# The second norm's variance as one number per position, spread by GpSimd and TensorE

## The chip, the cores and the metric

The kernel runs on one core of a Trainium2 chip. The metric is the device time of one execution in microseconds; the median of three runs before is 4703.75 us. The core has TensorE (PE; its weight loads are listed as PEld), VectorE (DVE), ScalarE (ACT), GpSimd (POOL) and the queue of SyncE (SP), which issues the transfers.

## The reference, cut to what matters

```python
# x: (4, 512, 64, 64) fp32, channels second
p = _conv(out, Wproj, 1)                  # out: the attention's result
mu = p.mean(axis=(0, 2, 3), keepdims=True)
var = p.var(axis=(0, 2, 3), keepdims=True)
p = (p - mu) * jax.lax.rsqrt(var + EPS)
p = p * bn_gamma[None, :, None, None] + bn_beta[None, :, None, None]
y = x + p
yt = y.transpose(0, 2, 3, 1)
mu2 = yt.mean(axis=-1, keepdims=True)     # over the 512 channels of a position
var2 = yt.var(axis=-1, keepdims=True)
yt = (yt - mu2) * jax.lax.rsqrt(var2 + EPS) * ln_gamma + ln_beta
return yt.transpose(0, 3, 1, 2)
```

What comes ahead of it (three convolutions, attention with 8 heads, a softmax) is untouched by the change.

## The kernel before

The program has three stages, one after the other: `keys_and_values`, `attention` and `norms`. Attention leaves the projected result in a scratch tensor `p_scr` in HBM and the statistics of the first norm in `stats`. Only `norms` is edited.

`norms` works on 32 chunks (4 images, 8 chunks each) of 512 positions. A tile of a chunk has the channels on the 128 partitions, four channel blocks (CT = 4) and 512 positions (CH = 512): 128x2048 fp32, 1 MiB. For each chunk the engines do this:

- SP loads `p_in` and `x_in` (four slots each) and stores `o` (two slots).
- ScalarE forms `bn` = a * p + b (L995, four instructions of 128x512).
- GpSimd adds `y` = x + bn (L1026).
- TensorE forms `mean_ps` by multiplying with `mean_w`, a 128x128 matrix filled with 1/512 (L1039, four matmuls, accumulated over the channel blocks). Each column of the result holds the mean of a position, repeated on all 128 partitions. An fp32 matmul is two instructions in the profile.
- VectorE subtracts: `d` = y - mean (L1082). ScalarE squares it: `sq` (L1006). TensorE sums the squares in the same way: `var_ps` (L1046), again repeated on all partitions.
- ScalarE takes the root, `dev` (L1001, 128x512), VectorE the reciprocal, `ln` (L1072, 128x512), and the product `z` = d * ln (L1075). ScalarE applies the last scale and bias: `o` (L1011).

The order is written out by hand as a software pipeline. Each engine runs `step(s)` for s = 0, 1, 2 and so on; in step s it works on several chunks: ScalarE does bn of chunk s, dev of s-3, sq of s-2, o of s-4, in that order; GpSimd y of s; TensorE mean of s-1, var of s-2; VectorE ln and z of s-3, then d of s-1; SP the loads of s+2, then the store of s-4. Semaphores hold an engine until its inputs are ready and its buffers (two for most tiles, four for `d`) are free. Each engine and queue takes its instructions in the order in which they are written.

Of the kernel before, what the change touches and what calls it, by code (L numbers as in the profile page):

```python
# [5 lines left out]
ALU = mybir.AluOpType  # L6
# [6 lines left out]
P = 128  # L13
# [20 lines left out]
def conv_attention(nc, x, wq, wk, wv, bias, wp, bn_gamma, bn_beta, ln_gamma, ln_beta, out):  # L34

    B, C, H, W = x.shape
    CT = C // P
    DK = C // NH
    NR = H * W // RS
    CH = 512
    NCH = H * W // CH
    MT = NR // P
    ROWS = CH // W
    assert NCH == MT and CH // RS == P and DK * 2 == P  # L50

    k_scr = nc.dram_tensor("k_scr", (B, NH, 2, DK, NR), F32, kind="Internal").ap()
    v_scr = nc.dram_tensor("v_scr", (B, CT, P, MT, 2, P), F16, kind="Internal").ap()
    f_scr = nc.dram_tensor("f_scr", (B, P, CT), F32, kind="Internal").ap()
    p_scr = nc.dram_tensor("p_scr", (B * NCH, CT, P, CH), F32, kind="Internal").ap()

    x_chunks = x.rearrange("b (ct p) (t r) w -> b t p ct (r w)", p=P, r=ROWS)
    out_chunks = out.rearrange("b (ct p) (t r) w -> b t p ct (r w)", p=P, r=ROWS)  # L60

    with ExitStack() as whole:
        ident = whole.enter_context(nc.sbuf_tensor("ident", [P, P], F32))
        stats = whole.enter_context(nc.sbuf_tensor("stats", [P, CT, B * NCH, 6], F32))
        keys_and_values(nc, x_chunks, wk, wv, ident, k_scr, v_scr, f_scr, B, C, CT, MT, CH, W)
        attention(nc, x_chunks, wq, wp, bias, ident, stats, k_scr, v_scr, f_scr, p_scr,
                  B, C, CT, NR, MT, CH, NCH, DK)
        norms(nc, x_chunks, out_chunks, p_scr, stats, bn_gamma, bn_beta, ln_gamma, ln_beta,
              B, C, CT, CH, NCH)


# [813 lines left out]
                    chunk(c)  # L885


def norms(nc, x_chunks, out_chunks, p_scr, stats, bn_gamma, bn_beta, ln_gamma, ln_beta,
          B, C, CT, CH, NCH):


# [2 lines left out]
    with ExitStack() as ctx:  # L894
        def sb(name, shape, dt=F32):
            return ctx.enter_context(nc.sbuf_tensor(name, shape, dt))

        def sem(name):
            return ctx.enter_context(nc.semaphore(name))
# [13 lines left out]
        y = sb("y", [P, 2, CT, CH])  # L913
        d = sb("d", [P, 4, CT, CH])
        sq = sb("sq", [P, 2, CT, CH])
        dev = sb("dev", [P, 2, CH])
        ln = sb("ln", [P, 2, CH])
        z = sb("z", [P, 2, CT, CH])
        o = sb("o", [P, 2, CT, CH])
        mean_ps = [ctx.enter_context(nc.psum_tensor(f"mean_ps{i}", [P, CH], F32)) for i in range(2)]  # L920
        var_ps = [ctx.enter_context(nc.psum_tensor(f"var_ps{i}", [P, CH], F32)) for i in range(2)]

        vecs_landed = sem("vecs_landed")
        w_done = sem("mean_w_done")
# [9 lines left out]
        var_done = sem("var_done")  # L934
        dev_done = sem("dev_done")
        ln_done = sem("ln_done")
        z_done = sem("z_done")
        o_done = sem("o3_done")
        stored = [sem(f"stored{i}") for i in range(2)]
# [15 lines left out]
        with nc.Block() as block:  # L955

            @block.sync
            def _(sp):
                for i, v in enumerate((bn_gamma, bn_beta, ln_gamma, ln_beta)):
                    sp.dma_start(vecs[:, i, :], v).then_inc(vecs_landed, 16)  # L960

                def load(s, j):
                    wait(sp, bn_done, s - 3)
                    sp.dma_start(p_in[:, j], p_scr[s].rearrange("ct p n -> p ct n")).then_inc(p_landed[j], 16)
                    wait(sp, y_done, s - 3)
                    sp.dma_start(x_in[:, j], x_chunks[s // NCH, s % NCH]).then_inc(x_landed[j], 16)

                def step(s, j, u):

                    if there(s + 2, CHUNKS):  # L970
                        load(s + 2, (j + 2) % 4)
                    if there(s - 4, CHUNKS):
                        sp.wait_ge(o_done, s - 3)
                        sp.dma_start(out_chunks[(s - 4) // NCH, (s - 4) % NCH], o[:, j % 2]
                                     ).then_inc(stored[j % 2], 16)
                load(0, 0)
                load(1, 1)
                run(sp, step, 4)
                for j in range(2):
                    sp.wait_ge(stored[j], 16 * CHUNKS // 2)  # L980

            @block.scalar
            def _(act):
                act.wait_ge(w_done, 2)
                act.wait_ge(coef, CT)
                nc.scalar.activation(std[:, :], moments[:, :, 1], ACT.Sqrt, bias=eps[:, :]).then_inc(std_done, 1)
                act.wait_ge(coef, COEFS)
                act.wait_ge(vecs_landed, 64)

                def step(s, j, u):  # L990
                    if there(s, CHUNKS):
                        act.wait_ge(p_landed[j], 16 * u + 16)
                        wait(act, y_done, s - 1)
                        for ct in range(CT):
                            last = nc.scalar.activation(bn[:, j % 2, ct], p_in[:, j, ct], ACT.Identity,  # L995
                                                        bias=b_bn[:, ct:ct + 1], scale=a_bn[:, ct:ct + 1])
                        last.then_inc(bn_done, 1)
                    if there(s - 3, CHUNKS):
                        act.wait_ge(var_done, s - 2)
                        wait(act, ln_done, s - 4)  # L1000
                        nc.scalar.activation(dev[:, (j + 1) % 2], var_ps[(j + 1) % 2][:, :], ACT.Sqrt,  # L1001
                                             bias=eps[:, :]).then_inc(dev_done, 1)
                    if there(s - 2, CHUNKS):
                        act.wait_ge(d_done, s - 1)
                        wait(act, var_done, s - 3)
                        nc.scalar.activation(sq[:, j % 2], d[:, (j + 2) % 4], ACT.Square).then_inc(sq_done, 1)  # L1006
                    if there(s - 4, CHUNKS):
                        act.wait_ge(z_done, s - 3)
                        wait(act, stored[j % 2], 16 * (2 * u + j // 2 - 2))
                        for ct in range(CT):  # L1010
                            last = nc.scalar.activation(o[:, j % 2, ct], z[:, j % 2, ct], ACT.Identity,  # L1011
                                                        bias=vecs[:, 3, ct:ct + 1], scale=vecs[:, 2, ct:ct + 1])
                        last.then_inc(o_done, 1)
                run(act, step, 4)

            @block.gpsimd
            def _(pool):
                nc.gpsimd.memset(mean_w[:, :], 1.0 / C).then_inc(w_done, 1)
                nc.gpsimd.memset(eps[:, :], EPS).then_inc(w_done, 1)

                def step(s, j, u):
                    pool.wait_ge(bn_done, s + 1)
                    pool.wait_ge(x_landed[j], 16 * u + 16)
                    wait(pool, d_done, s - 1)
                    wait(pool, mean_done, s - 1)
                    nc.gpsimd.tensor_tensor(y[:, j % 2], x_in[:, j], bn[:, j % 2], ALU.add).then_inc(y_done, 1)  # L1026
                run(pool, step, 0)

            @block.tensor
            def _(pe):  # L1030
                pe.wait_ge(w_done, 2)

                def step(s, j, u):
# [8 lines left out]
                    if there(s - 2, CHUNKS):  # L1042
                        pe.wait_ge(sq_done, s - 1)
                        wait(pe, dev_done, s - 3)
                        for ct in range(CT):
                            mm = nc.tensor.matmul(var_ps[j % 2][:, :], mean_w[:, :], sq[:, j % 2, ct],  # L1046
                                                  start=(ct == 0), stop=(ct == CT - 1))
                        mm.then_inc(var_done, 1)
                run(pe, step, 2)

            @block.vector
            def _(dve):
# [14 lines left out]
                def step(s, j, u):  # L1067
                    i = (j + 1) % 2
                    if there(s - 3, CHUNKS):
                        dve.wait_ge(dev_done, s - 2)  # L1070
                        wait(dve, z_done, s - 4)
                        nc.vector.reciprocal(ln[:, i, :], dev[:, i, :]).then_inc(ln_done, 1)  # L1072
                        dve.wait_ge(ln_done, s - 2)
                        wait(dve, o_done, s - 4)
                        nc.vector.tensor_tensor(z[:, i], d[:, (j + 1) % 4],  # L1075
                                                ln[:, i, :].unsqueeze(1).to_broadcast([P, CT, CH]),
                                                ALU.mult).then_inc(z_done, 1)
                    if there(s - 1, CHUNKS):
                        dve.wait_ge(mean_done, s)
# [2 lines left out]
                        nc.vector.tensor_tensor(d[:, (j + 3) % 4], y[:, i],  # L1082
                                                mean_ps[i][:, :].unsqueeze(1).to_broadcast([P, CT, CH]),
                                                ALU.subtract).then_inc(d_done, 1)
                run(dve, step, 3)


# [35 lines left out]
```

## Time and profile before

| | |
|---|---|
| median of 3 runs | 4703.75 us (4699.96 to 4704.05) |
| span of the profiled execution | 4702.7 us, mean granted clock 0.984 |
| busy, share of the span | PE 95%, DVE 75%, ACT 65%, POOL 25% |
| the stage norms | from about 4380 us to the end, 323 us |
| in 4480 to 4520 us, of 40 us | DVE 39.86, ACT 35.23, PE 33.05, POOL 18.81 |

Matmuls are pipelined, and their ends are modelled in the profile, so a busy PE is not one at its peak. The granted clock is TensorE's, as a share of 2.4 GHz; it has two levels, 1.00 and 0.50 (1.2 GHz). A row of a group gives the busy time of all its instructions together and the mean of one; where instructions overlap, the sum of the means is more than the busy time.

### The profile page before, as it was taken

What the parts mean: (1) busy time and instruction counts of PE and PEld (TensorE: products, weight loads), DVE (VectorE), ACT (ScalarE), POOL (GpSimd) and SP (SyncE); (2) the same over time, 40 slices, a digit from 0 to 9 for tenths busy, and PEclk for the clock granted to TensorE, in tenths of its full rate; (3) what the DMA queues carried; (4) which work ended last, traced back from release to release, by engine and by line L of the source; (5) the groups of instructions that cost most, each with busy time, mean ns of one, the idle gap of its engine ahead of it and who ended that gap; (6) DMA issues with size and microseconds to landing.
All of it is one profiled execution on the core that took longest, in us unless ns stands there. A gap on an engine that the chain in (4) does not pass through costs nothing. (4 is left out here: it accounts for less than half of the span.)

```text
span 4702.7 us, 83800 instructions
## 1 busy us (share of the span) xinstructions
PE 4464.1 (95%) x25752; PEld 3238.9 (69%) x25752; DVE 3535.1 (75%) x5152; ACT 3037.9 (65%) x5235; POOL 1190.4 (25%) x1442
## 2 busy tenths in 40 slices
PE   7999997899999999999999999999999999999787
PEld 6787875677777777777777777777777777777332
DVE  2202012888888888888888888888888888888699
ACT  2101011777777777777777777777777777777687
POOL 5444441111111112121111111111111222111443
PEclk9999998999999999999999999999999999999898
DMA  4322223223322322332233222332232233222797
GB/s 138 85 67 76 75 76 94 95 92 101 99 90 94 103 92 90 98 103 92 90 94 103 92 90 93 100 99 90 94 103 92 90 96 105 92 90 72 262 348 261
DMA packets 278094, 507.57 MB, mean 108 GB/s; under 512 B 43408, under 2 KB 92560, under 8 KB 277904
## 3 DMA queue, kind: packets, MB, share of 16 engines
q1 hardware_dynamic: 225616, 480.62, 31.4%
q10 hardware_dynamic: 52288, 25.18, 2.2%
q14 instruction: 164, 1.34, 0.1%
q8 instruction: 26, 0.43, 0.0%
HBM read 346.30 MB, written 92.28 MB: 93 GB/s over the span
## 5 line engine op out<-in xcount | busy, mean ns | idle before, releaser
L686 ACT ACTIVATE pt_hi<-t_ps 128x512 f16<-128x512 f32 x2048 | 1111.9, 595 | 731.2 <-PE t_ps L594 641.9
L781 DVE TENSOR_REDUCE neg_max<-s_ps 128x1 f32<-128x1024 f32 x1024 | 1251.8, 1222 | 355.1 <-PE s_ps L582 336.1
L766 DVE SCALAR_TENSOR_TENSOR pt_lo<-t_ps,pt_hi 128x512 f16<-128x512 f32 x2048 | 1304.8, 678 | 39.9 <-ACT pt_hi L686 35.7
L698 ACT ACTIVATE probs<-s_ps,shift 128x1024 f32<-128x1024 f32 x1024 | 1142.5, 1116 | 126.4 <-DVE shift L785 57.0
L594 PE MATMUL t_ps<-ident,probs 128*128 128x128 f32 x8192 | 1081.9, 275 | 69.3 <-ACT probs L698 66.2
L594 PEld LDWEIGHTS t_ps<-ident,probs 128*128 128x128 f32 x8192 | 929.1, 141 | 280.9 <-DVE pt_lo L766 125.7
L855 POOL TENSOR_TENSOR inv_wide<-inv,ones 128x128 f32<-128x128 f32 x512 | 194.0, 400 | 2289.3 <-DVE inv L803 1241.1
L582 PE MATMUL s_ps<-k_sb,q_x 128*128 128x512 f32 x2048 | 695.9, 421 | 4.5 <-DMA q_y<-q_x 4.5
L582 PE MATMUL s_ps<-k_sb,q_y 128*128 128x512 f32 x2048 | 646.9, 397 | 0.0
L610 PE MATMUL pv_ps<-pt_hi,v_sb 128*64 128x512 f16 x4096 | 624.8, 385 | 0.0
L315 DVE TENSOR_TENSOR k_lo<-t_ps,k_hi 128x512 fp32r<-128x512 f32 x32 | 22.1, 692 | 628.1 <-ACT k_hi L271 628.1
L582 PEld LDWEIGHTS s_ps<-k_sb,q_x 128*128 128x128 f32 x2048 | 345.3, 189 | 205.6 <-issue 161.3
L582 PEld LDWEIGHTS s_ps<-k_sb,q_y 128*128 128x128 f32 x2048 | 385.6, 188 | 91.7
L610 PE MATMUL pv_ps<-pt_lo,v_sb 128*64 128x512 f16 x2048 | 391.4, 379 | 0.0
L610 PEld LDWEIGHTS pv_ps<-pt_hi,v_sb 128*64 128x64 f16 x4096 | 188.0, 109 | 190.9 <-issue 85.6
L785 DVE TENSOR_SCALAR shift<-neg_max,bias_sb 128x1 f32<-128x1 f32 x1024 | 279.5, 273 | 37.3
L871 POOL TENSOR_TENSOR o_lo<-o_sb,o_hi 128x512 f32 (+1 forms) x128 | 164.5, 1285 | 527.5 <-ACT o_hi L727 527.5
L197 POOL TENSOR_TENSOR x_hi<-x_in,ones 128x256 fp32r<-128x256 f32 x256 | 185.3, 759 | 374.0 <-PE v_ps L227 344.5
L566 PE MATMUL g_ps<-x_hi,wq_hi 128*128 128x512 f32 x512 | 223.3, 436 | 22.8 <-DVE wq_lo L823 22.8
L227 PE MATMUL k_ps<-w_hi,x_hi 128*128 128x512 f32 x512 | 207.6, 406 | 28.4 <-POOL x_lo L203 28.4
L268 ACT COPY v_all<-v_ps 128x512 f32 x32 | 18.8, 586 | 324.3 <-PE v_ps L227 324.3
L556 PE MATMUL g_ps<-o_hi,wp_hi 128*128 (+1 forms) x512 | 224.8, 439 | 2.7 <-ACT proj L715 2.7
(94 smaller groups left out, 6071.9 us busy)
## 6 DMA issues: line engine op xcount, KB each, us to landing
k_sb<-k_scr SPq DMA_DIRECT2D x256, 512.0 KB, 3.9
v_sb<-v_scr SPq DMA_DIRECT2D x128, 512.0 KB, 3.4
x_in<-x SPq DMA_DIRECT2D x63, 1024.0 KB, 7.8
x_in<-x SPq DMA_DIRECT2D x128, 256.0 KB, 3.4
q_x<-q_y SPq DMA_DIRECT2D x256, 128.0 KB, 2.2
q_y<-q_x SPq DMA_DIRECT2D x256, 128.0 KB, 2.3
p_scr<-proj SPq DMA_DIRECT2D x128, 256.0 KB, 2.0
p_in<-p_scr SPq DMA_DIRECT2D x32, 1024.0 KB, 7.3
```

Of the source, the lines that this page charges most:

```text
L227: mm = nc.tensor.matmul(ps[j][:, :], a, w[:, kv * KT + kt, :], start=(kt == 0 and n == 0), stop=(kt == KT - 1 and n == 2))
L556: mm = nc.tensor.matmul(g_ps[:, :], w[:, kt, mo * P:(mo + 1) * P], a[:, cc % 2, kt, :], start=(kt == 0 and n == 0), stop=(kt == CT - 1 and ...
L566: mm = nc.tensor.matmul(g_ps[:, :], w[:, ct, p * P:(p + 1) * P], a[:, ct, :], start=(ct == 0 and n == 0), stop=(ct == CT - 1 and n == 2))
L582: mm = nc.tensor.matmul(ps[:, m * CH:(m + 1) * CH], q[:, p % 2, hh, nt * P:(nt + 1) * P], k_sb[:, p % 2, hh, m * CH:(m + 1) * CH], start=( ...
L594: mm = nc.tensor.transpose(t_ps[half][:, i * P:(i + 1) * P], probs[:, k % 2, m * P:(m + 1) * P], ident[:, :])
L610: mm = nc.tensor.matmul(pv_ps[own, :], v_sb[:, p % 2, mt, v, own], pt[:, p % 2, hh, mt, :], start=(mt == 0 and n == 0), stop=(mt == MT - 1 ...
L686: nc.scalar.mul(pt_hi[:, p % 2, k // NT, half * (MT // 2):(half + 1) * (MT // 2), (k % NT) * P:(k % NT + 1) * P], t_ps[half].rearrange("p ...
L698: nc.scalar.activation(probs[:, k % 2, :], s_ps[k % 2][:, :], ACT.Exp, bias=shift[:, k % 2:k % 2 + 1], accum_out=sums[:, p % 2, k % NT, k ...
L766: nc.vector.scalar_tensor_tensor(out=pt_lo[at], in0=t_ps[half].rearrange("p (t n) -> p t n", n=P), scalar=P_SCALE, in1=pt_hi[at], op0=ALU. ...
L781: nc.vector.tensor_reduce(neg_max[:, b], s_ps[k % 2][:, :], AX.X, ALU.max, negate=True).then_inc(max_done, 1)
L785: nc.vector.tensor_scalar(shift[:, b], neg_max[:, b], bias_sb[:, h:h + 1], bias_sb[:, h:h + 1], ALU.subtract, ALU.add).then_inc(shift_done, 1)
L855: last = nc.gpsimd.tensor_tensor(inv_wide[:, i], inv[:, 2 * half + i, :].unsqueeze(2).to_broadcast([P, 2, DK]), ones.rearrange("p (h d) -> ...
```

## The change

The variance is formed as one number per position, with the positions on the partitions. TensorE takes a 128x128 block of `sq` as the weights and one column of `mean_w` as the moving operand: the result is one column of 128 positions. Four blocks of positions (PT = 4) and four channel blocks make 16 matmuls in place of 4. Root and reciprocal then work on 128x4. GpSimd spreads each of the numbers along 128 columns (`wide`, a product with ones, 128x512), and TensorE transposes the four blocks of `wide` into `rs_ps`, where each column again holds the factor of a position on all partitions. `z` reads its factor there, in PSUM, instead of in SBUF, and is done one step later (chunk s-4), as are `o` and the store (chunk s-5). GpSimd's `wide` of chunk s-3 comes behind `y` of chunk s; TensorE's transposes of chunk s-3 come behind var of s-2. The diff, without the declarations of semaphores and the handing over of `ident`:

```diff
@@ norms: tiles @@
-        dev = sb("dev", [P, 2, CH])
-        ln = sb("ln", [P, 2, CH])
+        PT = CH // P
+        ones = sb("ones3", [P, P])
+        dev = sb("dev", [P, 2, PT])
+        ln = sb("ln", [P, 2, PT])
+        wide = sb("wide", [P, 2, PT, P])
+        rs_ps = [ctx.enter_context(nc.psum_tensor(f"rs_ps{i}", [P, CH], F32)) for i in range(2)]
@@ SP @@
-                    if there(s - 4, CHUNKS):
-                        sp.wait_ge(o_done, s - 3)
-                        sp.dma_start(out_chunks[(s - 4) // NCH, (s - 4) % NCH], o[:, j % 2]
-                                     ).then_inc(stored[j % 2], 16)
+                    if there(s - 5, CHUNKS):
+                        sp.wait_ge(o_done, s - 4)
+                        sp.dma_start(out_chunks[(s - 5) // NCH, (s - 5) % NCH], o[:, (j + 1) % 2]
+                                     ).then_inc(stored[(j + 1) % 2], 16)
@@ ScalarE @@
-                        nc.scalar.activation(dev[:, (j + 1) % 2], var_ps[(j + 1) % 2][:, :], ACT.Sqrt,
+                        nc.scalar.activation(dev[:, (j + 1) % 2], var_ps[(j + 1) % 2][:, 0:PT], ACT.Sqrt,
                                              bias=eps[:, :]).then_inc(dev_done, 1)
...
-                    if there(s - 4, CHUNKS):
-                        act.wait_ge(z_done, s - 3)
-                        wait(act, stored[j % 2], 16 * (2 * u + j // 2 - 2))
+                    if there(s - 5, CHUNKS):
+                        i = (j + 1) % 2
+                        act.wait_ge(z_done, s - 4)
+                        wait(act, stored[i], 16 * (2 * u + (j - 7) // 2 + 1))
@@ GpSimd @@
+                nc.gpsimd.memset(ones[:, :], 1.0).then_inc(w_done, 1)
+                pool.wait_ge(w_done, 3)
...
+                    if there(s - 3, CHUNKS):
+                        i = (j + 1) % 2
+                        pool.wait_ge(ln_done, s - 2)
+                        wait(pool, rs_done, s - 4)
+                        nc.gpsimd.tensor_tensor(wide[:, i], ln[:, i].unsqueeze(2).to_broadcast([P, PT, P]),
+                                                ones.rearrange("p (o n) -> p o n", o=1).to_broadcast([P, PT, P]),
+                                                ALU.mult).then_inc(wide_done, 1)
@@ TensorE @@
                         pe.wait_ge(sq_done, s - 1)
                         wait(pe, dev_done, s - 3)
-                        for ct in range(CT):
-                            mm = nc.tensor.matmul(var_ps[j % 2][:, :], mean_w[:, :], sq[:, j % 2, ct],
-                                                  start=(ct == 0), stop=(ct == CT - 1))
+                        for t in range(PT):
+                            for ct in range(CT):
+                                mm = nc.tensor.matmul(var_ps[j % 2][:, t:t + 1], sq[:, j % 2, ct, t * P:(t + 1) * P],
+                                                      mean_w[:, 0:1], start=(ct == 0), stop=(ct == CT - 1))
                         mm.then_inc(var_done, 1)
-                run(pe, step, 2)
+                    if there(s - 3, CHUNKS):
+                        pe.wait_ge(wide_done, s - 2)
+                        wait(pe, z_done, s - 4)
+                        for t in range(PT):
+                            mm = nc.tensor.transpose(rs_ps[i][:, t * P:(t + 1) * P], wide[:, i, t], ident[:, :])
+                        mm.then_inc(rs_done, 1)
+                run(pe, step, 3)
@@ VectorE @@
                         dve.wait_ge(dev_done, s - 2)
-                        wait(dve, z_done, s - 4)
+                        wait(dve, wide_done, s - 4)
                         nc.vector.reciprocal(ln[:, i, :], dev[:, i, :]).then_inc(ln_done, 1)
-                        dve.wait_ge(ln_done, s - 2)
-                        wait(dve, o_done, s - 4)
-                        nc.vector.tensor_tensor(z[:, i], d[:, (j + 1) % 4],
-                                                ln[:, i, :].unsqueeze(1).to_broadcast([P, CT, CH]),
+                    if there(s - 4, CHUNKS):
+                        dve.wait_ge(rs_done, s - 3)
+                        wait(dve, o_done, s - 5)
+                        nc.vector.tensor_tensor(z[:, j % 2], d[:, j],
+                                                rs_ps[j % 2][:, :].unsqueeze(1).to_broadcast([P, CT, CH]),
                                                 ALU.mult).then_inc(z_done, 1)
```

## Rows read from the trace of the kernel before

**Rows 1.** Busy time of each engine, granted clock, DMA share and GB/s, two stretches

```profile
4400.00:4420.00 20.00, 19.11 (x44) 8.37 (x43) 13.23 (x6) 14.02 (x17) 11.36 (x4) 0.97 1.05 386
...
4480.00:4520.00 40.00, 33.05 (x75) 13.54 (x73) 39.86 (x15) 35.23 (x44) 18.81 (x5) 1.00 1.00 341
```

**Rows 2.** Chain that ended last, last stage: start us, us, what

```profile
4396.49 6.04 PE mean_ps L1039 x8
...
4428.22 3.35 DVE ln L1072
...
4507.71 1.39 DVE d L1082
...
4673.44 3.35 DVE ln L1072
```

**Rows 3.** Groups of instructions of the last stage, shapes kept apart

```profile
L1026 POOL TENSOR_TENSOR y<-x_in,bn 128x2048 f32<-128x2048 f32 x32 | 145.0, 4531 | 142.8 <-PE mean_ps L1039 77.4 <-DVE d L1082 54.1 <-ACT bn L995 11.3
...
L1039 PE MATMUL mean_ps<-y,mean_w 128*128 128x512 f32 x256 | 117.4, 602 | 18.5 <-POOL y L1026 18.5
L1075 DVE TENSOR_TENSOR z<-d,ln 128x2048 f32<-128x2048 f32 x32 | 109.7, 3427 | 1.1
L1072 DVE RECIPROCAL ln<-dev 128x512 f32<-128x512 f32 x32 | 106.9, 3341 | 5.6 <-ACT dev L1001 5.6
L995 ACT ACTIVATE bn<-p_in,b_bn,a_bn 128x512 f32<-128x512 f32 x128 | 93.4, 801 | 7.2 <-DMA p_in<-p_scr 7.2
L1011 ACT ACTIVATE o<-z,vecs 128x512 f32<-128x512 f32 x128 | 93.3, 800 | 2.9 <-DVE z L1075 2.9
L1082 DVE TENSOR_TENSOR d<-y,mean_ps 128x2048 f32<-128x2048 f32 x32 | 72.8, 2276 | 16.3 <-PE mean_ps L1039 16.3
...
L1001 ACT ACTIVATE dev<-var_ps,eps 128x512 f32<-128x512 f32 x32 | 21.5, 673 | 8.8 <-PE var_ps L1046 8.8
...
L871 POOL TENSOR_TENSOR o_lo<-o_sb,o_hi 128x512 fp32r<-128x512 f32 x2 | 2.6, 1284 | 7.7 <-ACT o_hi L727 7.7
...
L594 PE MATMUL t_ps<-ident,probs 128*128 128x128 f32 x8 | 1.1, 280 | 0.6 <-ACT probs L698 0.6
...
L986 ACT ACTIVATE std<-moments,eps 128x4 f32<-128x4 f32 x1 | 0.3, 298 | 0.0
...
L1059 DVE RECIPROCAL rstd<-std 128x4 f32<-128x4 f32 x1 | 0.2, 178 | 1.8 <-ACT std L986 1.8
```

**Rows 4.** Instructions in order of time, last stage: start us, us, engine

```profile
4546.31 1.91 ACT L1006 ACTIVATE sq<-d 128x2048 f32<-128x2048 f32 x1 [1.00 <-DVE d L1082]
4546.51 4.53 POOL L1026 TENSOR_TENSOR y<-x_in,bn 128x2048 f32<-128x2048 f32 x1 [4.58 <-PE mean_ps L1039]
...
4548.27 0.30 PEld L1046 LDWEIGHTS var_ps<-sq,mean_w 128*128 128x128 f32 x2 [2.81 <-ACT sq L1006]
4548.27 3.70 PE L1046 MATMUL var_ps<-sq,mean_w 128*128 128x512 f32 x8 [1.99 <-ACT sq L1006]
...
4549.57 3.62 DVE L1075 TENSOR_TENSOR z<-d,ln 128x2048 f32<-128x2048 f32 x1
...
4557.38 5.40 PE L1046 MATMUL var_ps<-sq,mean_w 128*128 128x512 f32 x8 [1.98 <-ACT sq L1006]
...
4671.65 3.60 PE L1039 MATMUL mean_ps<-y,mean_w 128*128 128x512 f32 x8
...
4692.84 2.29 DVE L1075 TENSOR_TENSOR z<-d,ln 128x2048 f32<-128x2048 f32 x1
```

**Rows 5.** Instructions in order of time, TensorE, attention stage

```profile
1998.46 1.03 PE L594 MATMUL t_ps<-ident,probs 128*128 128x128 f32 x8
```

**Rows 6.** Busy time and granted clock, one stretch of norms, two of attention

```profile
4558.30:4561.60 3.30, 3.30 (x5) 1.35 (x4) 3.27 (x2) 3.30 (x6) 1.85 (x1) 0.50 1.00 376
2807.00:2810.50 3.50, 1.47 (x11) 1.13 (x10) 2.77 (x5) 2.61 (x5) 0.00 (x0) 1.00 0.01 2
2810.60:2814.00 3.40, 3.40 (x10) 2.63 (x9) 1.47 (x4) 2.23 (x5) 0.76 (x2) 0.51 0.00 0
```

More of the change, by code:

```diff
@@ L67, in conv_attention @@
                   B, C, CT, NR, MT, CH, NCH, DK)
-        norms(nc, x_chunks, out_chunks, p_scr, stats, bn_gamma, bn_beta, ln_gamma, ln_beta,
+        norms(nc, x_chunks, out_chunks, p_scr, ident, stats, bn_gamma, bn_beta, ln_gamma, ln_beta,
               B, C, CT, CH, NCH)
@@ L885, in _, with norms @@
                     chunk(c)
-def norms(nc, x_chunks, out_chunks, p_scr, stats, bn_gamma, bn_beta, ln_gamma, ln_beta,
+def norms(nc, x_chunks, out_chunks, p_scr, ident, stats, bn_gamma, bn_beta, ln_gamma, ln_beta,
           B, C, CT, CH, NCH):
@@ L936, in norms @@
         ln_done = sem("ln_done")
+        wide_done = sem("rstd_wide_done")
+        rs_done = sem("rs_done")
         z_done = sem("z_done")
@@ L971, in step @@
                         load(s + 2, (j + 2) % 4)
-                    if there(s - 4, CHUNKS):
-                        sp.wait_ge(o_done, s - 3)
-                        sp.dma_start(out_chunks[(s - 4) // NCH, (s - 4) % NCH], o[:, j % 2]
-                                     ).then_inc(stored[j % 2], 16)
+                    if there(s - 5, CHUNKS):
+                        sp.wait_ge(o_done, s - 4)
+                        sp.dma_start(out_chunks[(s - 5) // NCH, (s - 5) % NCH], o[:, (j + 1) % 2]
+                                     ).then_inc(stored[(j + 1) % 2], 16)
                 load(0, 0)
                 load(1, 1)
-                run(sp, step, 4)
+                run(sp, step, 5)
                 for j in range(2):
@@ L1006, in step @@
                         nc.scalar.activation(sq[:, j % 2], d[:, (j + 2) % 4], ACT.Square).then_inc(sq_done, 1)
-                    if there(s - 4, CHUNKS):
-                        act.wait_ge(z_done, s - 3)
-                        wait(act, stored[j % 2], 16 * (2 * u + j // 2 - 2))
+                    if there(s - 5, CHUNKS):
+                        i = (j + 1) % 2
+                        act.wait_ge(z_done, s - 4)
+                        wait(act, stored[i], 16 * (2 * u + (j - 7) // 2 + 1))
                         for ct in range(CT):
-                            last = nc.scalar.activation(o[:, j % 2, ct], z[:, j % 2, ct], ACT.Identity,
+                            last = nc.scalar.activation(o[:, i, ct], z[:, i, ct], ACT.Identity,
                                                         bias=vecs[:, 3, ct:ct + 1], scale=vecs[:, 2, ct:ct + 1])
                         last.then_inc(o_done, 1)
-                run(act, step, 4)
+                run(act, step, 5)
             @block.gpsimd
@@ L1019, in _ @@
                 nc.gpsimd.memset(eps[:, :], EPS).then_inc(w_done, 1)
+                nc.gpsimd.memset(ones[:, :], 1.0).then_inc(w_done, 1)
+                pool.wait_ge(w_done, 3)
                 def step(s, j, u):
[L1022 to L1027, printed above, removed]
+                    if there(s, CHUNKS):
+                        pool.wait_ge(bn_done, s + 1)
+                        pool.wait_ge(x_landed[j], 16 * u + 16)
+                        wait(pool, d_done, s - 1)
+                        wait(pool, mean_done, s - 1)
+                        nc.gpsimd.tensor_tensor(y[:, j % 2], x_in[:, j], bn[:, j % 2], ALU.add).then_inc(y_done, 1)
+                    if there(s - 3, CHUNKS):
[5 more added lines that the diff above has]
+                                                ALU.mult).then_inc(wide_done, 1)
+                run(pool, step, 3)
             @block.tensor
@@ L1084, in step @@
                                                 ALU.subtract).then_inc(d_done, 1)
-                run(dve, step, 3)
+                run(dve, step, 4)
 def kernel(x, L0_conv_Wq, L0_conv_Wk, L0_conv_Wv, L0_conv_bias, L0_conv_Wproj, L0_conv_bn_gamma,
```

## The prediction

> **What bounds the kernel now.** I read the share of the span first, to see where the edited function runs, then the granted clock and the DMA share by stretch, then the chain that ended last, then the groups of instructions of the last stage, and last the instructions in order of time. The last stage begins at about 4380 us and is 323 us of the 4703; nothing ahead of it is edited. In its middle VectorE is busy 39.86 us of 40 and ScalarE 35.23, and the DMA share is 1.00 at 341 GB/s; TensorE has 33.05 [rows 1]. The chain of waits is a repetition of VectorE's own work, 3.35 us of reciprocal and then, behind the product z, the subtraction d [rows 2]. So VectorE, which never waits, sets the pace. From the reciprocal at 4428.22 to the one at 4673.44 there are 27 steps: 245.22 / 27 = 9.08 us each [rows 2]. Some 28 steps go at this pace (the stage's first steps are filled by loads, the last ones drain), so 1 us a step is 28 us.
>
> The reader should check this with the means: ln 3.34 + z 3.43 + d 2.28 = 9.05 us [rows 3]. Nearly as much lies on ScalarE: bn and o take 2.92 us each for their four overlapping instructions (93.4 us / 32), sq 1.91 [rows 4], dev 0.67, in all 8.4, or about 8.1 from start to start (bn and o start again 0.1 before the last of them ends).
>
> **What the change does to each engine, in one step.**
>
> VectorE. ln shrinks from 128x512 to 128x4; the 128x4 reciprocal of this stage took 178 ns [rows 3], so 3.16 us go. z takes its factor from PSUM. z lasts 3.62 us where it starts under GpSimd's y (4549.57, y runs to 4551.04) and 2.29 where GpSimd is idle [rows 4]; d, which has one operand in PSUM, is 2.28 everywhere. I take 2.29 for z, 3.6 as the upper bound. VectorE then has 0.18 + 2.29 + 2.28 = 4.75 us, at most 6.1. It is out of the question as the bound.
>
> ScalarE. dev goes from 673 to about 298 ns, the price of the 128x4 square root of this stage [rows 3]: 8.1 - 0.4 = 7.7 us a step.
>
> GpSimd. y stays 4.53. wide writes 128x512: the same engine's 128x512 two-input operation takes 1284 ns [rows 3]. Sum 5.8 us. The three setup items (one memset more) are below 1 us and lie under the first loads.
>
> DMA. Three transfers of 1 MiB a step, as before: 3.146 MB. The queue reached 386 GB/s over 20 us [rows 1], so it can't turn a step round in less than 3.146 / 386 = 8.15 us. Stores go out one step later, behind the loads of the same step as before; four input slots are unchanged, so no load starts later.
>
> The Trainium skill (DMA: Bandwidth & Descriptors, Specifications) gives about 358 GB/s as a core's share of HBM, which would make this floor 8.8 us. The 386 GB/s of rows 1 are above that figure, and the measured rate decides.
>
> TensorE, where the case is decided. mean is untouched: 8 instructions, 3.60 us, of which the last is 0.60, so one every 0.43 and 3.43 us a step [rows 3, 4]. var had the same 3.43. It becomes 16 matmuls with sq as the weights and one moving column, and since each matmul of this stage is two instructions (256 for 128), that is 32 weight loads with 32 tiny matmuls. The trace has no such matmul. Lower bound: a weight load paced by nothing else. Eight transposes ran in 1.03 us, of which the last is 0.28, so one every 0.107 us [rows 3, 5], and the first two loads of var, each 0.19 long, cover 0.30 us together, so 0.11 apart [rows 4]. Upper bound: the 0.19 of a load, one behind the other. I take 0.108, since both rows of short work agree: 32 x 0.108 = 3.46 us (upper bound 6.1). rs is four transposes: 4 x 0.108 = 0.43. Hand-overs from other engines cost 0.05 us (sq ends at 4548.22, PE starts at 4548.27 [rows 4]); I allow 0.2 for a step. At full clock TensorE has 3.43 + 3.46 + 0.43 + 0.2 = 7.5 us, 0.6 more than now, and still no bound.
>
> But that holds at full clock only. The granted clock of this stage already falls now and then: in the step in which var starts at 4557.38, after 1.98 us without work, the clock is 0.50 from 4558.3 to 4561.6 and var takes 5.40 us instead of 3.70 [rows 4, 6]. The same happens in the attention stage: 3.5 us with 1.47 us of matmuls and ten weight loads, then 0.51 for the next stretch [rows 6]. Today nobody pays for these falls, since VectorE is the bound and TensorE has 2 us to spare. After the change the array streams one column for each weight load over 3.46 us in every step, which is nearer to the idle stretches of rows 6 than to anything that kept the clock up. So I expect a fall in each step, during var, and the next mean to begin at half clock. The trace prices this: the stage's first mean, begun at half clock, took 6.04 us against 3.60 [rows 2, 4]. Sum for a step: mean 6.04 + var 3.46 (it begins while the clock is still high) + rs 0.43 + 0.2 = 10.13 us, 1.05 above 9.08. TensorE becomes the bound, and what VectorE and ScalarE gain turns into waits for var_ps and rs_ps.
>
> The Trainium skill (TensorE: Matmul & The Clock Gate, Part 1) puts it as a default state that is throttled and that activity releases; by it the sum is the 10.13 above, without it 8.15, the DMA floor.
>
> New waits. rs of chunk s-3 waits for wide, which GpSimd does behind y of chunk s, and mean of chunk s is queued behind rs. The longest loop through this is mean, d 2.28, y 4.53, wide 1.28, rs 0.43, mean 3.43 over two steps: 12.0 and some hops, 6.2 us a step, 7.5 with a slow mean. It is hidden below 8.15.
>
> The ends. The first steps are bound by the loads; no change. At the end, from the last mean (4671.65 + 3.60) to the last instruction at 4702.7 there are 27.4 us now [rows 4]. After: d 2.3, sq 1.9, var about 5.2 (partly at half clock), dev 0.3, ln 0.2, wide 1.3, rs 0.4, z 2.3, o 2.9, the store 4.6 as now, hops 1 to 2: 23.4. So 4 us less, since the last two chunks no longer queue behind 3.35 us reciprocals.
>
> Sum: 4702.7 + 28 x 1.05 - 4 = 4728. The profiled execution's span is 1 us under the median of the runs, so 4729.
>
> **Rivals.**
> (a) The clock stays high, the other side. If loads with one column count as work, TensorE has 7.5 us, ScalarE 7.7, and the DMA's 8.15 sets the pace: 28 x -0.93 = -26, ends -4: 4674 (4664 if the DMA reaches ScalarE's 7.8). For it: mean and rs are contiguous work of 3.9 us a step. Against it: rows 6. It decides from the point where a step costs TensorE less than 9.08, that is, when the fall costs under 1.5 us.
> (b) The clock falls, but costs only the 1.7 us that one fall costs var today (5.40 against 3.70): 7.5 + 1.7 = 9.2 us, 28 x 0.12 - 4 = -1: 4703, no change.
> (c) The small pairs are slower than 0.108 us. At 0.19: 3.43 + 6.1 + 0.43 + 0.2 = 10.2 at full clock, 4731; with the clock's cost on top 12.2 to 12.8, 4787 to 4804.
> (d) The clock never comes back: mean 6.9, var 6.9, rs 0.9, 0.2 = 14.9 us, 28 x 5.8 - 4: 4862. Against it: mean is eight full matmuls, and after such stretches the clock rose each time.
> By the rule of the skill on 358 GB/s, (a) would give 4703 - 28 x 0.28 - 4 = 4692; it has 0.02 of (a)'s chance.
>
> **How the numbers follow.** Forecast (10.1 a step) 0.54; (a) 0.22; (b) 0.12; (c) 0.08; (d) 0.04. The forecast's own range is 4706 to 4776: from 9.3 us a step to a slow mean and the 1.7 us of var together, 11.8. The range for 8 in 10 must reach into (a): 4668 to 4776 leaves out part of (a), (c) and (d), about 0.15. A difference under 0.2% (9 us) can't be told from none. Slower than 4713: most of the forecast, (c), (d): 0.62. Within: (b) and the edge of the forecast: 0.14. Faster: (a) and a little of (b): 0.24.
>
> **What the next profile would show.** Right: reciprocals of about 180 ns, z at 2.3 us, VectorE and ScalarE with gaps, PE with few; a granted clock that alternates within each step; mean groups of 5 to 6.5 us; DMA share below 1. The loads of var 0.11 us apart at full clock. Wrong: a granted clock of 1.00 through the stage (then (a)), mean at 3.60 with var above 5 us at full clock (then (c)), PE idle before rs with wide as the releaser (the new wait is not hidden), or z still at 3.6.

## The result and the profile after

The changed kernel takes 4684.03 us (median of 5 runs, 4673.81 to 4690.86) against 4700.27 for the kernel before (5 runs, the three of above and two more, 4698.72 to 4704.05). The ratio is 0.9962, 95% interval 0.995 to 0.9975: 0.4% faster. The prediction had 4729 and slower as the likeliest outcome. The time is inside the stated range, on the other side of no change. The runs of the changed kernel also lie further apart than those of before, 17 us against 5.

The profiled execution has a span of 4685.7 us. Four stretches of its last stage follow, with the columns of [rows 1]: the stretch's length, busy us and instructions of PE, PEld, DVE, ACT and POOL, granted clock, DMA share, GB/s. The first stands against the one of the same window in [rows 1].

```profile
4480.00:4520.00 40.00, 40.00 (x219) 28.23 (x218) 23.27 (x15) 37.95 (x51) 27.76 (x10) 0.91 1.05 397
4600.00:4640.00 40.00, 40.00 (x190) 27.04 (x188) 21.29 (x14) 35.78 (x47) 26.23 (x10) 0.83 0.87 315
4501.60:4505.20 3.60, 3.60 (x35) 3.60 (x35) 2.22 (x1) 3.60 (x6) 1.95 (x2) 1.00 1.06 401
4505.50:4508.70 3.20, 3.20 (x5) 1.30 (x4) 2.37 (x2) 3.20 (x5) 3.11 (x1) 0.54 1.05 405
```

VectorE fell from 39.86 us of 40 to 23.27. TensorE rose from 33.05 to 40.00: it has no gap left, which points to it as the bound; e3 tests that. The clock, which the kernel before had at 1.00 over the same 40 us, averages 0.91. The third and the last line show where: 1.00 during var, 0.54 in the 3.2 us behind it, in which mean runs.

The groups of the last stage, as in [rows 3]:

```profile
L1056 PE MATMUL mean_ps<-y,mean_w 128*128 128x512 f32 x256 | 141.4, 706 | 18.6 <-POOL y L1036 18.6
...
L1064 PE MATMUL var_ps<-mean_w,sq 128*128 128x1 f32 x1024 | 123.8, 255 | 2.5 <-ACT sq L1012 2.5
...
L1100 DVE TENSOR_TENSOR z<-d,rs_ps 128x2048 f32<-128x2048 f32 x32 | 73.0, 2283 | 2.7 <-PE rs_ps L1071 2.4
...
L1041 POOL TENSOR_TENSOR wide<-ln,ones 128x512 f32<-128x512 f32 x32 | 33.4, 1044 | 21.1 <-DVE ln L1096 21.1
L1071 PE MATMUL rs_ps<-ident,wide 128*128 128x128 f32 x128 | 23.1, 309 | 0.7 <-POOL wide L1041 0.7
...
L1007 ACT ACTIVATE dev<-var_ps,eps 128x4 f32<-128x4 f32 x32 | 8.2, 258 | 38.8 <-PE var_ps L1064 38.8
L1096 DVE RECIPROCAL ln<-dev 128x4 f32<-128x4 f32 x32 | 5.7, 178 | 62.1 <-ACT dev L1007 62.1
```

The reader should see that ln is 178 ns, dev 258, z 2283 although y runs beside it; that the 1024 small pairs take 123.8 us in all, 3.9 a chunk with the last stretches at half clock; and that mean, whose instructions are untouched, rose from 117.4 us [rows 3] to 141.4. TensorE waited 0.7 us in all for wide.

The chain of waits, which was VectorE's in [rows 2], is TensorE's alone:

```profile
4419.01 3.44 PE mean_ps L1056 x8
...
4498.06 3.44 PE mean_ps L1056 x8
4501.50 3.46 PE var_ps L1064 x32
4504.96 0.50 PE rs_ps L1071 x4
4505.46 5.13 PE mean_ps L1056 x8
...
4553.23 5.13 PE mean_ps L1056 x8
4558.36 4.66 PE var_ps L1064 x32
4563.02 0.96 PE rs_ps L1071 x4
4563.98 5.11 PE mean_ps L1056 x8
...
4654.70 3.44 PE mean_ps L1056 x8
```

A step without a slow mean is 3.44 + 3.47 + 0.49 = 7.40 us, one with it 9.09. Up to 4553 us every third mean is slow. Later, two in a row are, and var between them takes 4.66 instead of 3.47. From the mean at 4419.01 to the one at 4654.70 there are 28 steps, 8.42 us each, against 9.08. That is 18.5 us, a little more than the 17.0 between the two spans. The ends gave nothing: mean of the fourth chunk starts at 4419.01 against 4417.25, 1.8 us later, and from the last mean (4654.70 + 3.44) to the end at 4685.7 there are 27.6 us, where there were 27.4.

### The profile page after: what moved, and what is told of

It reads as the page before. It is cut to its first block and busy times, and to the rows that moved or that the text cites. A ratio compares the mean times of both kernels' runs of the same rounds, so it can differ in the third digit from the quotient of the medians.

```text
span 4685.7 us, 85700 instructions
## 1 busy us (share of the span) xinstructions
PE 4495.1 (96%) x26648; PEld 3334.5 (71%) x26648; DVE 3403.4 (73%) x5152; ACT 3024.3 (65%) x5235; POOL 1224.9 (26%) x1475
## 5 line engine op out<-in xcount | busy, mean ns | idle before, releaser
L268 ACT COPY v_all<-v_ps 128x512 f32 x32 | 18.8, 587 | 325.4 <-PE v_ps L227 325.4
```

## The experiments

All times are medians. The ratio and its 95% interval are against the kernel before, run on the same chip (4703.8 us beside e1 to e4, 4705.6 beside e5 to e7, 4706.2 beside e8 and e9).

**e1: more columns for each small matmul.** The loads stay, each matmul streams 64 equal columns of mean_w, and dev reads the first of each 64.

```diff
-  matmul(var_ps[j % 2][:, t:t + 1],           sq[...block t, ct...], mean_w[:, 0:1], ...)
+  matmul(var_ps[j % 2][:, t * 64:(t + 1) * 64], sq[...block t, ct...], mean_w[:, 0:64], ...)
-  activation(dev[...], var_ps[...][:, 0:PT], ACT.Sqrt, ...)
+  activation(dev[...], var_ps[...][:, 0:PT * 64].rearrange("p (t n) -> p t n", n=64)[:, :, 0], ...)
```

> The changed kernel, with var's 32 small matmuls streaming 64 equal columns each instead of one (the weight loads are the same, 0.108 us apart; 64 columns of fp32 should fit under a load, since a transpose of 128 columns does). Theory A, TensorE's clock is what is left over: the changed kernel's steps are 7.40 us with the clock at 1.00 and 9.1 where it falls in mean, because var's stretch of 3.47 us does next to nothing in the array. Then here the granted clock stays at 1.00 through the stage, every mean takes 3.44, a step takes 7.4 to 7.9 us against 8.42 on average in the changed kernel, and the time is 14 to 29 us lower, 4655 to 4670. Theory B, the falls have another cause (the weight loads, or the transposes): granted clock and time as in the changed kernel, 4674 to 4691. Theory C, the transfers are the bound at 8.15 us a step, and the changed kernel's faster steps only catch up: clock 1.00, steps of 8.15, 4676.

Measured: 4661.3 us, ratio 0.9909 (0.9893 to 0.9926). The stretches of its profile, in the columns used before, and its groups of mean and var:

```profile
4480.00:4520.00 40.00, 39.82 (x228) 28.75 (x229) 23.20 (x17) 40.00 (x55) 28.07 (x11) 1.00 1.05 402
4560.00:4600.00 40.00, 39.90 (x240) 29.51 (x240) 25.03 (x17) 39.91 (x54) 29.85 (x11) 1.00 1.05 404
```

```profile
L1065 PE MATMUL var_ps<-mean_w,sq 128*128 128x64 f32 x1024 | 120.2, 276 | 2.7 <-ACT sq L1013 2.6
...
L1057 PE MATMUL mean_ps<-y,mean_w 128*128 128x512 f32 x256 | 118.4, 607 | 19.1 <-POOL y L1037 19.1
```

The clock is 1.00 to the end of the full steps, no mean in them is above 3.64 us, and var's group did not grow (120.2 us against 123.8). Means start at 4421.24 and, 27 steps later, at 4625.42: 7.56 us a step.

```profile
4421.24 3.44 PE mean_ps L1057 x8
...
4625.42 3.44 PE mean_ps L1057 x8
```

Theory A holds, B and C fall: nothing but the number of columns differs, and no step is 8.15 long. ScalarE is now busy 40.00 of 40: it is the next bound. The transfers are close behind it. At 402 GB/s three transfers of 1 MiB take 3.146 / 402 = 7.8 us, more than a step of 7.56, and they do fall behind: the median time from the issue of a load of x_in to its landing grows from 11.3 us (4440 to 4480) to 12.4 and 13.6 in the next two stretches of 40 us. Since loads are issued two chunks ahead, none came too late in the 27 steps.

**e2 and e6: 16 and 32 columns.** The same edit with n = 16 and n = 32.

> As the one with 64 columns, with 16. Theory A: between the changed kernel and the 64 columns: the clock falls less often than every third step, 4660 to 4684. If 16 do all that 64 do, the granted clock is 1.00 here too. Theory B: no difference from the changed kernel.

> The changed kernel with 32 equal columns per small matmul. With one column and with 16 every third step had a slow mean (5.13 us), with 64 none. Theory A says that there is a point between 16 and 64 from which the clock stays up; with 32 either no fall (4655 to 4665) or one rarer than every third step (4665 to 4680). Theory B, that 64 columns helped by something else than the clock (var's own pace, 3.47 us, did not move): as with 64, whatever the clock.

Measured: 4679.3 (0.9942, 0.9925 to 0.9958) with 16 and 4675.7 (0.9938, 0.9922 to 0.9955) with 32. In the full steps of both profiles every third mean takes 5.13 us (once, with 16 columns, only the fourth), and no two in a row are slow as in the changed kernel's first profile. Both expected falls rarer than every third step, and missed. Four pieces of the chain with 32 columns:

```profile
4479.50 5.13 PE mean_ps L1057 x8
...
4488.59 3.44 PE mean_ps L1057 x8
...
4495.99 3.44 PE mean_ps L1057 x8
...
4503.39 5.13 PE mean_ps L1057 x8
```

In this order of instructions, then, the clock fell in about every third step with 16 and 32 columns, and in no full step with 64. What 16 or 32 win over one column can't be told from the changed kernel's own spread.

**e3: half of var left out.** The squares are summed over two of the four channel blocks, so the variance is not the full one.

```diff
-  for ct in range(CT):       matmul(var_ps..., stop=(ct == CT - 1))
+  for ct in range(CT // 2):  matmul(var_ps..., stop=(ct == CT // 2 - 1))
```

> The changed kernel with var summed over two of the four channel blocks only (part of the sum is left out): 16 small pairs instead of 32. TensorE's step at full clock is 3.44 + 1.73 + 0.50 = 5.7 us, 7.4 with a slow mean. If TensorE is the bound of the changed kernel, the step falls to what comes next. By the prediction's floor for the transfers that is 8.15 us, by ScalarE's instructions 7.7. Theory A: 7.7 to 8.0 us, time 4662 to 4672. Theory C (transfers at 8.15): 4676. If something else than TensorE set the changed kernel's step (wide, the loop through GpSimd): still 8.4, 4684.

Measured: 4655.0 (0.9894, 0.9878 to 0.9911), below what theory A gave. With TensorE relieved, ScalarE runs without a gap. Its instructions in order of time:

```profile
4504.61 2.94 ACT L1018 ACTIVATE o<-z,vecs 128x512 f32<-128x512 f32 x4
4507.43 2.93 ACT L1001 ACTIVATE bn<-p_in,b_bn,a_bn 128x512 f32<-128x512 f32 x4
4510.25 0.26 ACT L1007 ACTIVATE dev<-var_ps,eps 128x4 f32<-128x4 f32 x1
4510.40 1.92 ACT L1012 ACTIVATE sq<-d 128x2048 f32<-128x2048 f32 x1
4512.20 2.94 ACT L1018 ACTIVATE o<-z,vecs 128x512 f32<-128x512 f32 x4
```

```profile
4480.00:4520.00 40.00, 37.14 (x147) 22.06 (x146) 25.30 (x17) 40.00 (x53) 29.72 (x11) 0.84 1.05 402
```

From o at 4504.61 to o at 4512.20 a step is 7.59 us. The clock is 0.84 in that stretch, and it no longer matters: TensorE has gaps (37.14 us of 40). So TensorE was the changed kernel's bound. The next one is ScalarE's 7.6, with the transfers (402 GB/s again) close behind, as in e1.

**e4: VectorE relieved, TensorE untouched.** The kernel before, in which the reciprocal works on 128x4 and z multiplies by the root: the division is left out.

```diff
-  reciprocal(ln[:, i, :], dev[:, i, :])
-  tensor_tensor(z[:, i], d[...], ln[:, i, :]...)
+  reciprocal(ln[:, i, 0:4], dev[:, i, 0:4])
+  tensor_tensor(z[:, i], d[...], dev[:, i, :]...)
   ... ScalarE, ahead of dev: waits for z_done in place of ln_done
```

> The kernel before, with the 128x512 reciprocal cut to 128x4 and z multiplying by the root instead (the reciprocal is left out of the result). This takes VectorE's 3.16 us away without touching TensorE: no small matmuls, no wide, no rs. VectorE has 0.18 + 3.5 + 2.28 = 6.0 us. What the whole edit could have given if its TensorE and GpSimd side were free: ScalarE's 8.1 us a step, 28 x -0.98 = -27 us, 4673. If the transfers bound at 8.15, 4674. If it comes out near the changed kernel (4684), the part on TensorE costs little; if z under y grows further, above 4690.

Measured: 4679.7 (0.9948, 0.9932 to 0.9965). It falls between the two figures expected, and the rows point to z and y, both with two operands in SBUF. VectorE and GpSimd in order of time:

```profile
4497.83 4.53 POOL L1026 TENSOR_TENSOR y<-x_in,bn 128x2048 f32<-128x2048 f32 x1 [0.85 <-ACT bn L995]
...
4498.57 5.94 DVE L1075 TENSOR_TENSOR z<-d,dev 128x2048 f32<-128x2048 f32 x1
...
4506.83 2.29 DVE L1075 TENSOR_TENSOR z<-d,dev 128x2048 f32<-128x2048 f32 x1
4506.94 6.58 POOL L1026 TENSOR_TENSOR y<-x_in,bn 128x2048 f32<-128x2048 f32 x1 [4.58 <-DVE d L1082]
```

z starts at 4498.57 while y runs to 4502.36, and takes 5.94 us where it takes 2.29 alone. Then y starts behind z, and takes 6.58 where it takes 4.53. Each waits for nearly as long as the other has been running beside it. The Trainium skill (SBUF — State Buffer, SBUF: two separate sides) describes a port pair that VectorE and GpSimd share: an exclusive lock which, when VectorE has two SBUF inputs, the first to start holds for its whole instruction. These rows agree.

**e7: only the operand moved to PSUM.** The kernel before, with the full reciprocal written to PSUM.

```diff
-  ln = sb("ln", [P, 2, CH])
+  ln_ps = [psum_tensor(f"ln_ps{i}", [P, CH], F32) for i in range(2)]
-  reciprocal(ln[:, i, :], dev[:, i, :])
+  reciprocal(ln_ps[i][:, :], dev[:, i, :])
   ... z reads ln_ps[i] in place of ln[:, i, :]
```

> The kernel before with one edit: the 128x512 reciprocal writes to PSUM and z reads it there. It keeps the 3.34 us reciprocal and leaves TensorE and GpSimd as they are; only z loses its second SBUF operand. If z was long because it met y on GpSimd, z falls from 3.6 to 2.3 us as in the changed kernel, VectorE has 3.34 + 2.28 + 2.28 = 7.9 us and ScalarE's 8.1 becomes the bound: steps of 8.1, 28 x -0.98, 4673 to 4680, as good as the changed kernel. If the reciprocal is slower into PSUM or z does not shorten, no change: 4700.

Measured: 4678.9 (0.9949, 0.9933 to 0.9966), as expected: as good as the changed kernel, without one small matmul.

```profile
4480.00:4520.00 40.00, 35.28 (x80) 14.82 (x80) 38.78 (x16) 39.98 (x51) 22.13 (x6) 1.00 1.05 390
```

```profile
L1073 DVE RECIPROCAL ln_ps<-dev 128x512 f32<-128x512 f32 x32 | 107.5, 3360 | 11.3 <-ACT dev L1002 10.6
...
L1076 DVE TENSOR_TENSOR z<-d,ln_ps 128x2048 f32<-128x2048 f32 x32 | 73.2, 2287 | 1.1
```

z is 2287 ns, the reciprocal still 3360. ScalarE has 39.98 us of 40, the clock is 1.00. Nothing but the place of one operand of z differs from the kernel before, so the place is what made z long there.

**e5 and e8: the thin stretch cut in two.** The changed kernel's instructions on TensorE in another order; e8 does it with 64 columns as well.

```diff
-  mean (4 matmuls), var (t = 0 to 3), rs
+  mean (ct = 0, 1), var (t = 0, 1), mean (ct = 2, 3), var (t = 2, 3), rs
```

> The changed kernel with the same instructions on TensorE in another order: half of mean, half of var, the other half of mean, the other half of var, then rs. No column more, no load less. Theory A1, the clock falls because one stretch of thin work (var, 3.46 us, then rs) is that long: with the stretch cut into two of 1.73 us the granted clock stays at 1.00 and no mean half is slow. The price is that mean ends half a var later and var begins half a mean earlier, so sq may be late for it by 0.5 us: steps of 7.6 to 8.0 us, time 4660 to 4672. Theory A2, only the amount of work in the array over a step counts (it is the same): clock and time as in the changed kernel, 4674 to 4691, or worse by the wait for sq.

> The order of e5 (half of mean, half of var, half of mean, half of var, rs) with 64 columns per small matmul. e5 took 4760 with a granted clock near 0.76 in the stage and waits of 0.2 to 0.4 us for sq. If the clock is what made e5 slow, here it stays at 1.00, a step is 7.4 us of TensorE plus up to 0.5 for sq, 7.6 to 8.0, and the time is 4660 to 4672. If the order itself costs it (the late d and sq), it stays above 4700 at full clock.

Measured: e5 4760.3 (1.0112, 1.0095 to 1.0129), e8 4683.2 (0.9949, 0.9932 to 0.9966). Both expectations for e5 failed: the clock fell more, not less. First its stretches and one slow step, then a stretch of e8:

```profile
4480.00:4520.00 40.00, 38.30 (x195) 25.75 (x193) 20.12 (x13) 34.34 (x44) 25.36 (x9) 0.87 0.95 336
4520.00:4560.00 40.00, 39.57 (x151) 28.16 (x152) 16.35 (x10) 26.90 (x36) 18.44 (x9) 0.64 0.81 276
```

```profile
4526.47 3.62 PE L1056 MATMUL mean_ps<-y,mean_w 128*128 128x512 f32 x4
4529.89 3.41 PE L1063 MATMUL var_ps<-mean_w,sq 128*128 128x1 f32 x16
```

```profile
4480.00:4520.00 40.00, 37.69 (x217) 26.39 (x216) 22.23 (x16) 38.32 (x51) 27.74 (x10) 1.00 1.04 388
```

And e8's chain over one step:

```profile
4501.55 1.79 PE mean_ps L1068 x4
4503.36 2.30 DVE d L1117
4505.68 1.92 ACT sq L1013
4507.64 2.00 PE var_ps L1064 x16
4509.64 1.79 PE mean_ps L1068 x4
```

In e5 all parts are slow in such a step: 1.7 us of mean takes about 3.5, 16 small pairs 3.41 (0.21 us each). In e8 the clock is 1.00, and a step takes 8.1 (mean halves start at 4501.55 and 4509.64). The loop that sets it is mean's second half, d, sq, var's first half. Both expectations for e8 failed as well: it lies between them. The order costs 0.54 us a step against e1, 15 of the 22 us between the two, and the rest of that is in the first steps. The other 77 us, from e8 to e5, are the clock's: only the number of columns differs. Why the same amount of work keeps the clock less well when it is spread finer stays open; no run here tells it. That TensorE waits for sq in this order does not suffice as a cause: these waits are 10.7 us in all in e5 and 18.8 in e8, which keeps 1.00.

**e9: the changed kernel again.**

> The changed kernel once more, beside the one above on the same chip: a second profile of its stage. If the pattern of two fast means and one slow is its normal course, at least half of its steps show it again, the step is 8.0 to 8.5 us on average and the time 4674 to 4691. If the first profile was an accident, the clock's share differs by more than 0.05 in the middle of the stage.

Measured: 4682.9 (0.9955, 0.9939 to 0.9972), its profiled span 4673.8. The means from 4424.50 to 4642.81 are 27 steps of 8.09 us. One pair of slow means stands at their start, and from 4459 on every third is slow:

```profile
4490.40 5.13 PE mean_ps L1056 x8
...
4499.49 3.44 PE mean_ps L1056 x8
...
4506.89 3.44 PE mean_ps L1056 x8
...
4514.29 5.13 PE mean_ps L1056 x8
```

Three steps of this pattern, 4490.40 to 4514.29, are 23.89 us, 7.96 each. The first profile, with pairs of slow means from 4553 on, had 8.42. The pattern, the step and the time are inside what was expected of the normal course; yet the clock of the two profiles differs by 0.12 in one stretch (4560 to 4600: 0.91 here, 0.79 in the first). So how often the clock falls differs from one execution to the next, and that is part of the spread of the runs. Another part lies ahead of the stage: of the 11.9 us between the two spans, 5.4 are there already at its first load (4377.5 against 4382.9).

## Why the prediction was wrong

- **VectorE, ScalarE and GpSimd: right.** ln 178 ns (178 said), z 2283 ns (2290), dev 258 (298), wide 1044 (1284). VectorE ceased to be the bound.
- **The pace of the small pairs: right.** 32 of them take 3.47 us, 0.108 each, rs 0.49 (0.43 said). The hand-overs of 0.2 us were not paid, since no input came late. The step at full clock is 7.40 (7.5 said).
- **TensorE becomes the bound, and the clock falls behind var: right as a mechanism.** Its pieces make up the chain of the full steps, and with the clock held in e1 the step goes from 8.42 to 7.56 us and the time is 23 us lower.
- **The size of the clock's cost: the step that failed.** The prediction had a fall in each step and mean at 6.04 us in each, 2.6 above full clock. Measured: 13 of the 29 means from 4419.01 to 4654.70 are slow, at 5.1 to 5.4, and four times var (4.4 to 4.7) and rs (0.96) are slow behind them, about 1.5 us each time. So 28 steps pay (13 x 1.7 + 4 x 1.5) / 28 = 1.0 us a step, not 2.6. The 6.04 came from the stage's first mean, after a long rest; within the stage a fall costs mean 1.69 us, as it had cost var 1.70 (5.40 against 3.70 [rows 4]). That row stood in rival (b) and was the better price. The frequency was read off nothing: [rows 6] show that a fall can follow little work, not how often. With 1.0 the sum is 7.4 + 1.0 = 8.4 and the sign turns: the break-even the prediction named was 1.5.
- **The transfers' floor of 8.15 us: wrong.** 386 GB/s was the rate of loads alone; with stores among them e1 moved 402, a floor of 7.8, and its 27 steps of 7.56 went below even that, on loads issued ahead. Rival (a) had 4674 for the clock at 1.00, and 4664 if ScalarE set the pace; e1 shows 4661. The changed kernel's DMA share is 1.05, where the prediction expected less than 1. The Trainium skill (DMA: Bandwidth & Descriptors, Specifications) has about 358 GB/s as a core's share of HBM. Both measured rates are above it, so it did not bind here.
- **The ends: wrong by 6 us.** From the last mean to the end there are 27.6 us, and 23.4 were said. With the last chunk alone, var runs wholly at half clock and takes 7.00 us, against the 5.2 taken (1.8 us). The last sq starts 1.3 us after its d has ended, behind the dev of the chunk before, and the last o waits 1.1 us for a store. The first steps, where no change was expected, took 1.8 us more.
- **The new wait for wide: right.** 0.7 us of waits in all.

The misses add up: 28 steps were 1.71 us shorter each than said, 48 us, and the ends 6 longer, which makes the 42 us between 4728 and the span of 4685.7. So the ends hid a part of the step's miss, by luck.

The Trainium skill (TensorE: Matmul & The Clock Gate, Part 1) has activity release the throttle. The traces agree in direction between one column and 64: the same weight loads with 64 columns behind each hold 1.00, with one column the clock of a stretch of 40 us is 0.79 to 0.96. With 16 and 32 columns a slow mean comes about as often as with one column in e9, and in e5 the same instructions in another order have the lower clock.

The best version measured that computes the full result is e1, 0.9909, 0.5% below the changed kernel. It keeps the short reciprocal and the PSUM operand of the change, and the clock stays up.

## What to carry to other kernels

When work is moved to TensorE as weight loads with hardly a column behind them, cost it at both clock levels, and take how often the clock falls as an unknown with its own bounds, since it alone may decide the sign. Columns that fit under a weight load can cost nothing: here 64 in place of one left var's time as it was and gave 0.5%. Before shrinking an operation, look whether its consumer is long for another reason: one operand moved to PSUM gave as much as the whole rewrite.

## What the runs showed that was not expected

- A fp32 matmul of one column and its 128x128 weight load go at 0.108 us, with 64 columns at 0.110 (3.52 us for 32), and with one column at 0.21 us at half clock.
- In e5 an order that spreads the same work more evenly has a granted clock of 0.64 to 0.87 in stretches of 40 us (4440 to 4640), against 0.79 to 0.96 for the changed kernel.
- Loads and stores together went at 402 to 404 GB/s on one core, loads alone at 386 [rows 1]. Steps shorter than this rate allows lasted for the 27 steps of e1, while the loads' median time from issue to landing grew from 11.3 to 13.7 us.
